# One transformer tower on one core: flag load, store waits, router bias and table loads moved

### Which function is being tuned?

```python
h = _L0_tok_ref(x, fside_BS_position, embeddings, centers, log_variances)
h = h + _L0_attn_ref(_layernorm(h), W_DQ, W_UQ, ...)
h = h + _L0_ffn_ref(_layernorm(h), w1, b1, w2, b2, router_w, router_b)
# in _L0_ffn_ref
logits = x @ router_w + router_b            # 4096 x 64
probs = softmax(logits); top_w, top_idx = top_k(probs, 42); top_w = softmax(top_w)
h = gelu(einsum('td,edh->teh', xt, w1) + b1)
y = einsum('teh,ehd->ted', h, w2) + b2
out = einsum('ted,te->td', y, comb)
```

### What was edited?

The flag is copied before the loop of mixed rows, and each engine loads it inside the first block. The waits for the twelve stores move from the end of that block to the gather's start (and into the general block's body), for which the ring buffer `mixed` and its semaphores live longer. The router bias of a quad is one product of 256 columns, issued ahead of the wait for the transposed tokens. A square-root activation is put ahead of the last copy of attention, the exponential warm-up goes behind the first norm of the routing, and a GELU on one column stands at the experts' start. At a sweep's end each group is copied once its own sum is done, and the first two steps of the next sweep wait for half of the additions each. The new one-column tiles are placed behind the others.

```diff
@@ embed_by_block
-            for k in range(HRING):
-                pool.wait_ge(stored[k], 16 * (LOADS // HRING))
+            load_flag(pool, "pool")
...
+        def load_flag(eng, name):
+            eng.wait_ge(flag_ready, 1)
+            flag_of[name] = eng.value_load(flag[0:1, 0:1], min_val=0, max_val=P)
...
+            load_flag(act, "act")
...
+            dve.wait_ge(flag_summed, 1)
+            dve.tensor_copy(flag[:], ps_a[0:1, 2 * TILES:2 * TILES + 1]).then_inc(flag_ready, 1)
             for i in range(LOADS):
+                if i == HRING:
+                    load_flag(dve, "dve")
                 dve.wait_ge(mixed_ready, i + 1)
...
-            dve.wait_ge(flag_summed, 1)
-            dve.tensor_copy(flag[:], ps_a[0:1, 2 * TILES:2 * TILES + 1])
...
+            load_flag(pe, "pe")
@@ embed_general
-        def engine_program(eng, body):
-            with eng.If(eng.value_load(flag[0:1, 0:1], min_val=0, max_val=P) > 0):
+        def engine_program(eng, name, body):
+            with eng.If(flag_of[name] > 0):
+                for k in range(HRING):
+                    eng.wait_ge(stored[k], 16 * STORES_OF)
                 body(eng)
@@ front, gpsimd
+            for k in range(HRING):
+                pool.wait_ge(stored[k], 16 * STORES_OF)
             def gather(q):
@@ attend, scalar
             all_steps(act, step)
+            act.activation(warm[:], rowsum[:, 0, 0:1], ACT.Sqrt)
             copy_mv(UNITS - 4)
@@ route, scalar
             act.activation(root[:], shifted[:], ACT.Sqrt).then_inc(rooted, 1)
-            act.activation(warm[:], shifted[:, 0:1], ACT.Exp, scale=0.0)
...
             norm(0)
+            act.activation(warm[:], shifted[:, 0:1], ACT.Exp, scale=0.0)
             copy_x(0)
@@ route, tensor
-                    pe.wait_ge(x_copied, q + 1)
                     after(pe, exp_one, q - 1)
+                    pe.matmul(ps_l[:, b, 0:QT * EXPERTS], ones_row[:],
+                              rb[:].unsqueeze(1).broadcast_to([1, QT, EXPERTS]), start=True, stop=False)
+                    pe.wait_ge(x_copied, q + 1)
                     for k in range(QT):
-                        of_tile = ps_l[:, b, k * EXPERTS:(k + 1) * EXPERTS]
-                        pe.matmul(of_tile, x_s[:, b, k * P:(k + 1) * P], rw[:], start=True, stop=False)
-                        last = pe.matmul(of_tile, ones_row[:], rb[:], start=False, stop=True)
+                        last = pe.matmul(ps_l[:, b, k * EXPERTS:(k + 1) * EXPERTS], x_s[:, b, k * P:(k + 1) * P], rw[:],
+                                         start=False, stop=(k == QT - 1))
@@ experts, scalar
+            act.activation(warm[:], ident[:, 0:1], ACT.Gelu)
             act.wait_ge(y_added, GROUPS)
...
-                act.wait_ge(summed, start + STEPS)
                 for g in range(GROUPS):
+                    hold(act, summed, start + (STEPS - GROUPS + g + 1))
                     act.activation(y_t[:, g, :], ps_y[:, g, :], ACT.Copy).then_inc(y_copied, 1)
@@ experts, tensor
-                pe.wait_ge(y_added, w * GROUPS + GROUPS)
                 for r in range(BODY):
+                    if r < 2:
+                        pe.wait_ge(y_added, w * GROUPS + (GROUPS - HC + r * HC))
```

More of the change, by code:

```diff
@@ L44 @@
 QUAD = 4
+HRING = 3
+STORES_OF = SLOT_TILES // QUAD // HRING
 LOADS_OF_ATTENTION = 8 + 8 * KV + 4
@@ L142, in lm_tower @@
             source = part("source", [P, TILES], I32)
+            mixed = part("mixed", [P, HRING, QUAD, DIM])
+            stored = [attention.enter_context(nc.semaphore(f"mixed_stored{k}")) for k in range(HRING)]
             w_loaded = attention.enter_context(nc.semaphore("w_loaded"))
@@ L151, in load_weights @@
                                           q_ln, kv_ln, q_hn, k_hn, rope_cos, rope_sin)
-                spent = embed_by_block(nc, tok, pos, centers, logvar, emb, e, ident, ones, ones_row, causal, npos,
-                                       wsum, rsum, source, flag, by_slot, mixed_rows, scattered, load_weights)
-                embed_general(nc, e, h, ident, npos, wsum, rsum, source, mixed_rows, flag, spent)
+                spent, flag_of = embed_by_block(nc, tok, pos, centers, logvar, emb, e, ident, ones, ones_row, causal,
+                                                npos, wsum, rsum, source, flag, by_slot, mixed, mixed_rows, stored,
+                                                scattered, load_weights)
+                embed_general(nc, e, h, ident, npos, wsum, rsum, source, mixed_rows, stored, flag_of, spent)
             with ExitStack() as mid:
@@ L159, in lm_tower @@
                 rms = mid.enter_context(nc.sbuf_tensor("rms", [P, TILES, NH], F32))
-                front(nc, h, ident, ones, w, w_loaded, wsum, rsum, source, mixed_rows, rows_back, qk, v_all, rms)
+                front(nc, h, ident, ones, w, w_loaded, wsum, rsum, source, mixed_rows, stored, rows_back, qk, v_all, rms)
                 attend(nc, h, ident, causal, w["out"], w["k_scale"], qk, v_all, rms, mv)
@@ L219, in embed_by_block @@
 def embed_by_block(nc, tok, pos, centers, logvar, emb, e, ident, ones, ones_row, causal, npos, wsum, rsum, source, flag,
-                   by_slot, mixed_rows, scattered, load_weights):
+                   by_slot, mixed, mixed_rows, stored, scattered, load_weights):
     QUADS = TILES // QUAD
     LOADS = SLOT_TILES // QUAD
-    HRING = 3
     table = e["table"]
@@ L273, in embed_by_block @@
         gauss_t = sb("gauss_t", [P, 2, QUAD * P])
-        mixed = sb("mixed", [P, HRING, QUAD, DIM])
         ps_g = ctx.enter_context(nc.psum_tensor("b_ps_g", [P, 4, 512], F32))
@@ L307, in embed_by_block @@
         mixed_copied = sem("mixed_copied")
-        stored = [sem(f"stored{k}") for k in range(HRING)]
         doubts_ready = sem("doubts_ready")
         flag_summed = sem("flag_summed")
+        flag_ready = sem("flag_ready")
+        flag_of = {}
+        def load_flag(eng, name):
+            eng.wait_ge(flag_ready, 1)
+            flag_of[name] = eng.value_load(flag[0:1, 0:1], min_val=0, max_val=P)
         block = ctx.enter_context(nc.Block(name="by_block"))
@@ L580, in _, with embed_general @@
                 mix(i)
+            load_flag(pe, "pe")
     assert numbers == list(range(numbers[0], numbers[-1] + 1))
-    return range(numbers[0], numbers[-1] + 1)
-def embed_general(nc, e, h, ident, npos, wsum_out, rsum_out, source, mixed_rows, flag, spent):
+    return range(numbers[0], numbers[-1] + 1), flag_of
+def embed_general(nc, e, h, ident, npos, wsum_out, rsum_out, source, mixed_rows, stored, flag_of, spent):
     RING = 4
@@ L656, in body @@
                 act.wait_ge(rows_out, 16)
-            engine_program(act, body)
+            engine_program(act, "act", body)
         @block.gpsimd
@@ L671, in _ @@
             pool.sem_clear(spent)
-            engine_program(pool, body)
+            engine_program(pool, "pool", body)
         @block.vector
@@ L710, in body @@
                     step(t, t % RING)
-            engine_program(dve, body)
+            engine_program(dve, "dve", body)
         @block.tensor
@@ L742, in body, with front @@
                 step(TILES, 0)
-            engine_program(pe, body)
-def front(nc, h, ident, ones, w, w_loaded, wsum, rsum, source, mixed_rows, rows_back, qk, v_all, rms):
+            engine_program(pe, "pe", body)
+def front(nc, h, ident, ones, w, w_loaded, wsum, rsum, source, mixed_rows, stored, rows_back, qk, v_all, rms):
     QUADS = TILES // QUAD
@@ L1119, in attend @@
         mv_ring = sb("a_mv_ring", [P, 4, 2])
+        warm = sb("a_warm", [P, 1])
         ps_s = ctx.enter_context(nc.psum_tensor("ps_s", [P, HEADS, SEQ], F32))
@@ L1631, in logit @@
                     b = q % 2
+                    after(pe, exp_one, q - 1)
+                    pe.matmul(ps_l[:, b, 0:QT * EXPERTS], ones_row[:],
+                              rb[:].unsqueeze(1).broadcast_to([1, QT, EXPERTS]), start=True, stop=False)
                     pe.wait_ge(x_copied, q + 1)
-                    after(pe, exp_one, q - 1)
                     for k in range(QT):
-                        of_tile = ps_l[:, b, k * EXPERTS:(k + 1) * EXPERTS]
-                        pe.matmul(of_tile, x_s[:, b, k * P:(k + 1) * P], rw[:], start=True, stop=False)
-                        last = pe.matmul(of_tile, ones_row[:], rb[:], start=False, stop=True)
+                        last = pe.matmul(ps_l[:, b, k * EXPERTS:(k + 1) * EXPERTS], x_s[:, b, k * P:(k + 1) * P], rw[:],
+                                         start=False, stop=(k == QT - 1))
                     last.then_inc(logits, 1)
@@ L1741, in experts @@
         y_t = sb("y_t", [P, GROUPS, GT])
+        warm = sb("f_warm", [P, 1])
         ps_h = ctx.enter_context(nc.psum_tensor("f_ps_h", [P, 2, HC, GT], F32))
```

### Where does the old version spend its time?

How to read it: one execution, slowest core, us unless ns; L and a number is a source line. 1 busy time by engine, 2 the same in 40 slices (tenths; PEclk the granted TensorE clock), 3 DMA queues, 4 the chain that set the end, 5 groups by cost and what they waited for, 6 DMA issues and landing times.

```text
span 1993.5 us, 28866 instructions
## 1 busy us (share of the span) xinstructions
PE 1822.1 (91%) x8486; PEld 1453.5 (73%) x8486; DVE 1778.8 (89%) x2271; ACT 1458.5 (73%) x2615; POOL 721.0 (36%) x471
## 2 busy tenths in 40 slices
PE   5456769997879999999999999999999999999998
PEld 3434546665658888888888888788888888888886
DVE  7639878885669999999999999799999999999997
ACT  2134558886768888888888888688888888888886
POOL 4245346663123333333333333233333333333330
PEclk9967779999569999999999999999999999999999
DMA  7500000000033333333333333233333333333331
GB/s 213 145 26 15 5 1 1 0 0 6 25 132 122 115 131 105 132 113 123 126 111 132 108 129 121 90 130 106 132 109 127 123 114 132 105 132 115 122 120 48
DMA packets 105257, 191.47 MB, mean 96 GB/s; under 512 B 13558, under 2 KB 86246, under 8 KB 88550
## 3 DMA queue, kind: packets, MB, share of 16 engines
q1 hardware_dynamic: 103166, 186.77, 27.5%
q0 software_dynamic: 2048, 4.20, 0.7%
HBM read 179.40 MB, written 11.53 MB: 96 GB/s over the span
## 4 chain that ended last, share of the span: by engine, by line
PE 70%; DVE 0%; issue 0%; ACT 0%; DVEq 0%; ACTq 0%
PE f_ps_h L1895 12%; PE f_ps_h L1896 12%; PE f_ps_h L1897 12%; PE f_ps_y L1906 12%; PE f_ps_y L1908 12%; PE f_ps_y L1907 12%; PE f_ps_y L1921 0%; DVE s_lo L1851 0%; DVE scaled L1845 0%; PE f_ps_h L1932 0%; ACT act_out L1806 0%; DVE h L1869 0%; ACT y_t L1830 0%; DVEq L1727 0%; PE f_ps_h L1877 0%
## 5 line engine op out<-in xcount | busy, mean ns | idle before, releaser
L1806 ACT ACTIVATE act_out<-f_ps_h,b_t 128x512 f32<-128x512 f32 x1024 | 648.8, 685 | 257.5 <-PE f_ps_h L1897 257.5
L1845 DVE TENSOR_TENSOR scaled<-act_out,c_row 128x1024 f32<-128x1024 f32 x512 | 752.9, 1471 | 41.9 <-ACT act_out L1806 41.4
L1851 DVE TENSOR_TENSOR s_lo<-scaled,s_hi 128x1024 fp32r<-128x1024 f32 x512 | 672.4, 1313 | 0.1
L1814 ACT ACTIVATE s_hi<-scaled 128x1024 fp32r<-128x1024 f32 x512 | 541.7, 1058 | 2.3 <-DVE scaled L1845 1.5
L1709 POOL CAST w_hi<-w_raw 128x512 fp32r<-128x512 f32 x128 | 200.2, 1564 | 912.4 <-PE f_ps_y L1908 897.4
L1895 PE MATMUL f_ps_h<-x_hi,w_hi 128*128 x1024 | 399.6, 390 | 2.1 <-DVE h L1869 1.5
L1906 PE MATMUL f_ps_y<-s_hi,w_hi 128*128 128x512 f32 x1024 | 398.7, 389 | 3.0 <-DVE s_lo L1851 3.0
L1896 PE MATMUL f_ps_h<-x_lo,w_hi 128*128 x1024 | 399.0, 390 | 0.0
L1897 PE MATMUL f_ps_h<-x_hi,w_lo 128*128 x1024 | 398.8, 389 | 0.0
L1907 PE MATMUL f_ps_y<-s_lo,w_hi 128*128 128x512 f32 x1024 | 398.4, 389 | 0.0
L1908 PE MATMUL f_ps_y<-s_hi,w_lo 128*128 128x512 f32 x1024 | 398.4, 389 | 0.0
(11 more groups left out here) (218 smaller groups left out, 1608.1 us busy)
## 6 DMA issues: line engine op xcount, KB each, us to landing
c_row<-comb_rows SPq DMA_DIRECT2D x128, 1024.0 KB, 4.9
w_raw<-in_w SPq DMA_DIRECT2D x256, 128.0 KB, 4.4
by_slot<-b_zeros SPq DMA_DIRECT2D x1, 3072.0 KB, 13.3
b_gauss_s<-by_slot SPq DMA_DIRECT2D x12, 256.0 KB, 5.5
mixed_rows<-b_mixed SPq DMA_DIRECT2D x12, 256.0 KB, 2.3
out<-h SPq DMA_DIRECT2D x8, 256.0 KB, 4.8
cent<-in_centers SPq DMA_DIRECT2D x1, 1536.0 KB
neg_prec<-in_logvar SPq DMA_DIRECT2D x1, 1536.0 KB
```

The source lines that it names most:

```text
L1806: last = act.activation(act_out[:, r % 2, c, :], ps_h[:, r % 2, c, :], ACT.Gelu, bias=b1_t[:, c, bass.ds(e, 1)])
L1814: act.activation(s_hi[:, r % RING], scaled[:, r % RING], ACT.Copy).then_inc(hi_ready, 1)
L1845: dve.tensor_tensor(scaled[:, r % RING], act_out[:, r % 2], c_row[:, k, g * GT:(g + 1) * GT].unsqueeze(1).broadcast_to([P, HC, GT]), ALU.m ...
L1851: dve.tensor_tensor(s_lo[:, r % RING], scaled[:, r % RING], s_hi[:, r % RING].bitcast(F32), ALU.subtract).then_inc(lo_ready, 1)
```

### How fast was the old version?

| what | value |
|---|---|
| median of 3 runs | 1992.67 us (1991.5 to 1993.55) |
| the profiled execution | 1995.3 us, span 1993.5 us |
| TensorE busy, share of the span | 1822.1 us, 91% |
| VectorE | 1778.8 us, 89% |
| ScalarE | 1458.5 us, 73% |
| mean granted TensorE clock | 0.951 |
| first expert product starts | 574.95 us |

### Did it help?

The edit saved 1.2% of the run time.

The changed kernel takes 1969.1 us (median of four runs, 1967.97 to 1971.24); the kernel before beside it took 1992.41 us. The ratio is 0.9882 with a 95% interval of 0.987 to 0.9895, so 23.3 us are gone.

What follows compares the result with a forecast made beforehand. The experts were taken as bound by TensorE and unchanged; gains come from seams ahead, where every engine waits. 5.5 (flag) + 10 (bias) + 1.6 (table loads) + 3 (boundary and end) = 20 us, giving 1972.5 us, range 1966 to 1980.

Steps and rivals of the forecast that it cites:

- the router bias: Routing: one wide product before the tokens' copy instead of eight bias products per quad, shortening VectorE's waits for logits; 10 us.
- a bound of 13.6 us: Routing: the most the bias change could gain, 2.5 us from the first logits wait plus 11.1 from the other seven.
- The seven waits behind the first: Routing: VectorE's later waits for logits, 11.1 us together or 1.6 each, held shorter than the saving per quad.
- The flag's seam: Between embedding and front: half of VectorE's 10.76 us idle goes, 5.5 us; the branch and two block closings stay.
- The table loads: Routing's start, ahead of the first norm: two loads of 1.28 us each, hidden for 1.0 and 0.6 us, 1.6 together.
- The boundary and the end: Experts' sweeps: early copies of three groups and half the additions waited for save 2 us there, 1 at the end.
- The early GELU load: Experts' start: the early GELU table hides behind the b2 products and is worth nothing.
- The way to a slower kernel: Attention, shifted in time: TensorE's clock 0.7 for four slices instead of 0.9, about 2012 us; chance of slower 0.02.
- eight products of 308 ns: Routing: a quad's bias products between the tokens' copy and the maximum, 2.5 us to be saved per quad.

### Why was the prediction right, and which term was too small?

The forecast was 1972.5 us, 20 us less than before; it came out at 1969.1, 23.3 less. Each seam gave up time in the way that was forecast; one term of the sum was too small.

**The main cause is the router bias.** Before, a quad's logits were sixteen products in the trace, eight of them for the bias, and all lay in a loop: VectorE's maximum, ScalarE's exponentials and copy of the next tokens, TensorE's logits, the next maximum. With the one wide bias product as the only change the kernel went from 1993.25 to 1981.17 us, 12.1 us, about half of the whole gain; VectorE's waits for the logits fell from 20.5 us in eight to 8.4 us in two, the same 12.1 us. With the bias put back into the changed kernel the period of a quad returned from 6.25 to 7.33 us and the time from the first to the last maximum from 42.5 to 52.1 us. The forecast of 10 us was the term that was mis-sized. It had a bound of 13.6 us from the waits and gave up 3.6 of it, since ScalarE's work per quad, which comes close to VectorE's, was thought to take part of the gain. The two are indeed close, 37.4 and 37.6 us busy in the windows below, but they run side by side: from the third maximum on VectorE waits for no logits and runs from one quad into the next. What was not gained of the bound lies in one wait. The seven waits behind the first were averaged at 1.6 us each, but the second was 4.71 us and could lose only the time saved per quad; it keeps 1.68 us.

**The one wide product, or its place?** The forecast put the wide product ahead of the tokens' copy. With it behind the wait for the copied tokens, where it lies on the path, the kernel took 1973.84 us; only the first two maxima waited longer, by 1.9 us in all, and 10 of the 12 us stayed. Once the loop through the logits is shorter than VectorE's own work, what is left in it costs nothing, so the place matters for the first two quads alone. Whether the smaller number of products counts, or that they no longer stand between the tiles' own, was not separated.

**TensorE's clock is not the cause.** It is granted 0.50 of full speed, the lower of its two levels (1.2 GHz), from the first to the last maximum in both kernels; the windows (us, busy time and count of each engine, granted clock, DMA share, GB/s) of before and of after:

```profile
506.00:558.00 52.00, 45.41 (x157) 35.64 (x156) 38.31 (x274) 38.67 (x144) 11.79 (x11) 0.50 0.05 11
```

```profile
492.00:534.00 42.00, 33.05 (x117) 22.96 (x115) 37.58 (x274) 37.44 (x142) 10.83 (x9) 0.50 0.07 16
```

VectorE does the same 274 instructions in 38.3 and 37.6 us; only TensorE's busy time falls, from 45.4 to 33.1 us.

**The flag's seam: forecast 5.5 us, measured 5.6.** Half of the idle time ahead of the front was expected to stay for the branch and the closings of the blocks. VectorE's idle time fell from 10.76 to 5.19 us; with the flag and the stores put back it was 10.57 us and the kernel took 1975.23 us. In the eight profiles, of both kernels and of the versions between them, it is 10.6 to 12.1 us the old way (four) and 5.2 to 5.5 us the new way (four). The flag's loads and the stores' waits were not taken apart.

**The table loads: forecast 1.6 us, measured 1.7.** The first of the two loads was forecast to go almost wholly into a wait (1.0 us) and the second partly (0.6). With the loads and the sweeps' boundary as before, the first maximum came 9.37 us after the last copy of the statistics instead of 7.67, and the square root 1.77 us after it instead of 0.74: 1.0 and 0.7 us. The square-root load now starts 4.9 us ahead of that copy, and the first norm runs ahead of the exponential's load. The Trainium skill (ScalarE: Activation LUTs, "Table sets: the hidden batching unit") says that copy and identity are in every table set; the trace agrees, as the norm's four Identity activations run at 485.73 us with the square root's table in place and no load between.

**The boundary and the end: forecast 2 and 1 us, measured 2.1 and 0.9.** TensorE's last wait in the old sweep to its first product in the new one took 7.34 us and takes 5.27 us, and in the other profiles it is 5.26 or 5.27 us with the new boundary (three) and 7.36 or 7.37 us with the old one (three). The early GELU load was forecast to be worth nothing. The first GELU does start sooner, 3.0 us after the first expert product instead of 4.3, but from that product to the last wait of the first sweep it takes 702.0 to 702.5 us in the four profiles with the early load and 701.3 to 702.7 us in the four without it, so nothing of it reaches the end; no run took it alone.

**The sum and what stays open.** By stretches of the traces the parts are 5.6 us for the seam, 4.3 to the first maximum (bias and loads), 9.6 behind it, 2.1 and 0.9 in the experts, 22.4 us in all against 23.3 measured, whose interval is 20.9 to 25.9. The first pair of profiles shows 26.3 us, because that execution of the kernel before lost about 4.5 us in gaps of VectorE which a second profile of it does not have. Not explained is that the kernel with the bias put back stood at 1984.81 us, 15.7 above the changed kernel; its profiled execution, the fastest of six, shows 11.3 us. All four versions with one part taken back or moved stand 0.7 to 3.4 us further above the changed kernel than their stretches say. The changed kernel was not timed beside them, so the difference between sessions is one explanation, and it is not shown. The kernel with the bias alone, timed beside the kernel before, says 12.1, which is taken here.

The way to a slower kernel, a lower clock in attention after the shift in time, did not happen: the last 195 us of attention (299 to 494 and 289 to 484 us) were granted 0.99 of full speed in both kernels, and from VectorE's first work in the front to the last copy of the statistics it took 387.2 us before and 387.3 us after. Its price was also too low: 40 us is a fifth of 200 us, while a clock of 0.7 instead of 0.9 would, by the ratio of the two, make 200 us of clock-bound work 57 us longer.

### What carries over to other kernels?

Where two engines hand work back and forth, count a saving on one of them once per round until the other engine's own work is the round, and nothing beyond; how many of its waits fall to zero is read from the list of waits, with the first ones taken singly and not by their mean. A small constant product that is added tile by tile is worth a single wide one, and idle time at the closing of a block is worth looking into for loads and waits that could stand elsewhere. Take a second profile of the kernel before, before a few microseconds of a long trace are put down to a change: front and attention alone took 387.2 us in one profile of it and 385.1 us in the other.

### What was not expected of the hardware?

Without bias products between them the tiles' own products come faster at the same granted clock of 0.50. In the kernel before, two of them, two bias products and the next two start at 515.67, 516.29 and 516.90 us, so a pair took 0.62 us from start to start; eight in a row take 1.97 us, of which the last one is 0.42, so they start 0.22 us apart where they were 0.31. No run shows why. A quad's logits behind the copy thus went from 16 x 0.31 = 4.9 us to 1.97 us, 3 us and not the 2.5 that the forecast added up from eight products of 308 ns. (That figure is the duration of a bias product's weight load; from start to start the products are 0.31 us apart, so it served by chance.)

A bias product with one row of weights was as dear as a tile's own with 128 rows: 444 against 446 ns, and the weight loads 308 against 310.

A table load is 1.28 us in every profile, and the activation behind it starts at once (the load at 494.53 us in the kernel before, the square root at 495.82). The Trainium skill (ScalarE: Activation LUTs, "What ACT_TABLE_LOAD costs") gives 1283 ns for the load, with which the trace agrees, and about 1380 ns of drain with it, for which there is no room in this trace.

The embedding of one and the same kernel can end several microseconds earlier or later: gaps of 1.95, 3.34 and 1.97 us on VectorE for which the trace names no cause in one profile of the kernel before, none in the other. At the longest one ScalarE and TensorE stood idle too, for 3.13 and 4.42 us, and all three began again between 49.16 and 49.27 us; what held them is not shown. The front of the same code begins between 96.8 and 99.5 us in four profiles.
